# Ternary FFN weights prepared in eight pieces inside the group loop, Bitnet weights quantised during the FFN and attention stages

**Profile.** The page is one execution under the profiler, slowest core; times in us unless marked ns, Lnnn a source line. Parts: engine busy times, 40 slices in busy tenths (PEclk is TensorE's granted clock), DMA queues, the critical chain, the costliest instruction groups (busy, mean ns, idle before and its releaser), DMA issues. The chain is left out here.

```text
span 1213.6 us, 17333 instructions; the slowest of 8 cores (1207.8 to 1213.6 us)
## 1 busy us (share of the span) xinstructions
PE 998.7 (82%) x6750; PEld 741.5 (61%) x6750; DVE 941.9 (78%) x932; ACT 669.3 (55%) x1095; POOL 835.3 (69%) x481
## 2 busy tenths in 40 slices
PE   2334898999899899989999999999899956978224
PEld 0112676777677687767767776777687734946112
DVE  1894978997898799789979987997988715345886
ACT  2226657856865775587478658856965312312223
POOL 0244878987996898799879968987999901111610
PEclk8666999999999999999999999999999978977566
DMA  8206001301410140022004001300310107000000
GB/s 242 67 19 227 1 13 57 124 1 37 156 36 1 54 140 1 19 87 87 1 19 174 1 18 41 135 1 2 130 45 1 36 0 236 1 1 1 1 0 17
DMA packets 37905, 67.73 MB, mean 56 GB/s; under 512 B 21440, under 2 KB 28352, under 8 KB 32192
## 3 DMA queue, kind: packets, MB, share of 16 engines
q1 hardware_dynamic: 37824, 66.63, 16.9%
HBM read 61.12 MB, written 5.51 MB: 55 GB/s over the span
## 5 line engine op out<-in xcount | busy, mean ns | idle before, releaser
L873 POOL TENSOR_TENSOR m_h<-m_h,m_c_b 128x1024 f32<-128x1024 f32 x256 | 599.4, 2370 | 92.5 <-DVE m_h L965 92.5
L965 DVE TENSOR_TENSOR_SCAN m_h<-m_dA,m_bu 128x1024 f32<-128x1024 f32 x256 | 571.3, 2271 | 44.5 <-PE m_bu L455 38.6
L712 ACT ACTIVATE m_dA<-m_delta,m_a_neg 128x504 f32<-128x504 f32 x512 | 333.6, 708 | 60.1 <-DVE m_h L965 60.1
L455 PE MATMUL m_bu<-m_diag,m_duT 64*128 64x256 f32 x2048 | 272.1, 400 | 37.1 <-DVE m_h L965 36.9
L476 PEld LDWEIGHTS m_y<-m_ident,m_h 128*128 128x128 f32 x2048 | 231.6, 142 | 79.4 <-issue 62.0
L476 PE MATMUL m_y<-m_ident,m_h 128*128 128x128 f32 x2048 | 274.7, 278 | 0.9 <-POOL m_h L873 0.9
L455 PEld LDWEIGHTS m_bu<-m_diag,m_duT 64*128 64x128 f32 x2048 | 186.7, 189 | 93.1 <-DVE m_h L965 55.4
L894 POOL TENSOR_TENSOR m_diag<-m_ident,m_bT 128x1024 f32<-128x1024 f32 x32 | 61.5, 1923 | 18.1 <-ACT m_bT L756 18.1
L535 PE MATMUL m_bank_q<-m_w_in,m_xg 128*128 128x128 f32 x512 | 63.2, 277 | 1.7 <-DVE m_sz L1014 1.7
L535 PEld LDWEIGHTS m_bank_q<-m_w_in,m_xg 128*128 128x128 f32 x512 | 60.3, 193 | 2.6 <-DVE m_sz L1014 2.0
L619 PE MATMUL m_bank_q<-m_w_out,m_sz 128*128 128x256 f32 x256 | 60.4, 380 | 1.6 <-DVE m_xtok L1023 0.9
(11 more groups left out here) (294 smaller groups left out, 1313.2 us busy)
## 6 DMA issues: line engine op xcount, KB each, us to landing
m_c_b<-c_scr SPq DMA_DIRECT2D x32, 1024.0 KB, 6.3
m_xg<-in_xT SPq DMA_DIRECT2D x32, 128.0 KB, 2.7
m_xtok<-in_x SPq DMA_DIRECT2D x8, 512.0 KB, 7.1
m_cg<-in_cT SPq DMA_DIRECT2D x8, 512.0 KB, 5.9
w_ternary<-m_c_b SPq DMA_DIRECT2D x2, 1024.0 KB, 3.9
t_w<-w_ternary SPq DMA_DIRECT2D x2, 1024.0 KB, 14.1
b_tern<-w_quantised SPq DMA_DIRECT2D x1, 1536.0 KB, 11.1
m_w_in<-in_w_in SPq DMA_DIRECT2D x1, 1024.0 KB, 7.3
```

The source lines that it names most:

```text
L455: last = nc.tensor.matmul(out, duT[rows, k % 3, tau, :], diag[rows, (4 * j + nq) % DIAG_RING, tau], start=True, stop=True)
L712: nc.scalar.activation(dA[:, block_no % DA_RING, :, n, :, 1:], by_tile(delta[:, k % DELTA_RING, :])[:, :, :, 1:], ACT.Exp, scale=a_neg[:, ...
L873: nc.gpsimd.tensor_tensor(h[:, s % H_RING], h[:, s % H_RING], c_b[:, nq].rearrange("p n (h b t) -> p h b n t", h=2, t=P)[:, half], ALU.mul ...
L965: nc.vector.tensor_tensor_scan(h[:, s % H_RING].rearrange("p b n t -> p (b n t)"), dA[:, block_no % DA_RING, half * 2:half * 2 + 2].rearra ...
```

**Timings so far.**

| what | before |
|---|---|
| median time of 3 runs (lowest to highest) | 1216.05 us (1215.88 to 1217.62) |
| the profiled execution: its time, its span | 1215.38 us, 1213.6 us |
| spans of the eight cores | 1207.8 to 1213.6 us |
| PE busy | 998.7 us (82%) |
| VectorE (DVE) busy | 941.9 us (78%) |
| GpSimd (POOL) busy | 835.3 us (69%) |
| ScalarE (ACT) busy | 669.3 us (55%) |
| 0 to 90 us of the span: PE, DVE, ACT, POOL busy | 28.7, 57.9, 22.3, 22.9 us |
| 240 to 960 us: PE, DVE, ACT, POOL busy | 692.2, 627.7, 484.6, 636.8 us |

**Task.**

```python
# ternary FFN: groups of 64 weights share a scale (w_fc, w_proj: 1024 x 256 each)
wb = w.astype(jnp.bfloat16)
wg = wb.reshape(-1, group_size)
scale = jnp.clip(jnp.mean(jnp.abs(wg), axis=-1, keepdims=True), 1e-08, None)
q = jnp.clip(jnp.round(wg / scale), -1.0, 1.0)
qs = (q * scale).reshape(w.shape).astype(w.dtype)
return w + jax.lax.stop_gradient(qs - w)
...
# Bitnet FFN: one scale for a whole matrix (w_gate, w_up, w_down: 1024 x 256 each)
scale = jnp.mean(jnp.abs(w)) + EPS
wq = jnp.clip(jnp.round(w / scale), -1.0, 1.0)
```

**Patch.** The class that prepared all the weights in the prologue is gone. Its ternary half becomes `TernaryPieces`: w_fc and w_proj are cut in four pieces of 128x512 each, and piece k is loaded, rounded, scaled and quantised in slots of turn k, finished on GpSimd in turn k + 1, and stored. It has buffers of its own. The Bitnet half moves behind the scan: two raw matrices are loaded with the other late loads, the third one later; ScalarE sums magnitudes during tiles 0, 1 and 3 of the ternary FFN, and VectorE quantises in the FFN stage and in the last tile of attention. The load of w_in is split in two halves, the second of which joins the later loads, `a_neg` and `w_out` are prepared at slot 14 of the prologue instead of ahead of it, and GpSimd's memset of the first column of dA moves to the start of turn -1.

```diff
--- before.py
+++ after.py
-class PreparedWeights:
...
-    ACT_AT, PE_AT, DVE_FFN_AT, POOL_AT = (9, 12), (10, 16), (15, 23), (25, 44)
-    DVE_SUM_AT, PE_TOTAL_AT, DVE_TERNARY_AT = 28, 32, (36, 40, 44)
...
+class TernaryPieces:
+    N, PER = 512, KD * HID // 512
+    ACT_AT, PE_AT, DVE_HIGH_AT, DVE_LOW_AT, DVE_SCALE_AT, POOL_AT = (9, 10), 20, 20, 24, 28, (6, 8)
+    def __init__(self, sem, sb, io, w_dram):
...
+    def part(self, t, k):
+        return t[k // self.PER][:, k % self.PER * self.N:(k % self.PER + 1) * self.N]
+    def load(self, sp, k):
+        if k >= 2:
+            sp.wait_ge(self.stored[k % 2], 16 * (k // 2))
+        sp.dma_start(self.w[:, k % 2], self.part(self.srcs, k)).then_inc(self.w_in[k % 2], 16)
+    def store(self, sp, k):
+        sp.wait_ge(self.w_ready, k + 1)
+        sp.dma_start(self.part(self.dsts, k), self.w[:, k % 2]).then_inc(self.stored[k % 2], 16)
+    def act(self, act, nc, k, m):
+        if m == self.ACT_AT[0]:
+            if k == 0:
+                act.wait_ge(self.ones_in, 16)
+                nc.scalar.activation(self.ones_bd[:], self.ones_f, ACT.Copy).then_inc(self.rounded, 1)
+            act.wait_ge(self.w_in[k % 2], 16 * (k // 2 + 1))
+            if k:
+                act.wait_ge(self.w_ready, k)
+            nc.scalar.activation(self.mag, self.w[:, k % 2], ACT.Abs).then_inc(self.mag_ready, 1)
+        if m == self.ACT_AT[1]:
+            nc.scalar.activation(self.wb, self.w[:, k % 2], ACT.Copy).then_inc(self.rounded, 1)
+    def pe(self, pe, nc, k, m):
+        if m == self.PE_AT:
+            pe.wait_ge(self.mag_ready, k + 1)
+            pe.wait_ge(self.rounded, 1)
+            pe.wait_ge(self.zgated, 4 * k + 4)
+            nc.tensor.matmul(self.bank[:], self.ones_bd[:], self.mag, start=True, stop=True).then_inc(self.summed, 1)
+    def dve(self, dve, nc, k, m):
+        if m == self.DVE_HIGH_AT:
+            dve.wait_ge(self.summed, k + 1)
+            nc.vector.tensor_scalar(self.tsc, self.bank[:], 1.0 / 64.0, 1e-8, ALU.mult, ALU.max).then_inc(self.scale_ready, 1)
+            dve.wait_ge(self.scale_ready, k + 1)
+            dve.wait_ge(self.rounded, k + 2)
+            if k:
+                dve.wait_ge(self.diff_ready, k)
+            nc.vector.scalar_tensor_tensor(self.high, self.tsc, 257.0 / 512.0, self.wb, ALU.mult, ALU.is_lt).then_inc(self.high_ready, 1)
+        if m == self.DVE_LOW_AT:
+            nc.vector.scalar_tensor_tensor(self.low, self.tsc, -257.0 / 512.0, self.wb, ALU.mult, ALU.is_gt).then_inc(self.low_ready, 1)
+        if m == self.DVE_SCALE_AT:
+            dve.wait_ge(self.high_ready, k + 1)
+            dve.wait_ge(self.low_ready, k + 1)
+            nc.vector.tensor_tensor(self.high, self.high, self.low, ALU.subtract).then_inc(self.value_ready, 1)
+            dve.wait_ge(self.value_ready, k + 1)
+            nc.vector.tensor_tensor(self.high, self.high, self.tsc, ALU.mult).then_inc(self.tern_ready, 1)
+    def pool(self, pool, nc, k, m):
+        if m == self.POOL_AT[0]:
+            pool.wait_ge(self.tern_ready, k + 1)
+            nc.gpsimd.tensor_tensor(self.diff, self.high, self.w[:, k % 2], ALU.subtract).then_inc(self.diff_ready, 1)
+        if m == self.POOL_AT[1]:
+            pool.wait_ge(self.diff_ready, k + 1)
+            nc.gpsimd.tensor_tensor(self.w[:, k % 2], self.w[:, k % 2], self.diff, ALU.add).then_inc(self.w_ready, 1)
...
-                for dst, src in ((w_in[:], io["w_in"]), (conv_w[:], io["conv_w"]), (conv_b[:], io["conv_b"])):
+                for dst, src in ((w_in[:, :, 0:DI], io["w_in"][:, :, 0:DI]), (conv_w[:], io["conv_w"]), (conv_b[:], io["conv_b"])):
                     sp.dma_start(dst, src).then_inc(first_in, 16)
-                loads = [(a_neg[:], io["a_log"]), (d_skip[:], io["d_skip"]), (b_dt[:], io["b_dt"]), (ident[:], io["ident"]),
+                loads = [(w_in[:, :, DI:], io["w_in"][:, :, DI:]), (a_neg[:], io["a_log"]), (d_skip[:], io["d_skip"]), (b_dt[:], io["b_dt"]), (ident[:], io["ident"]),
                          (w_x[:], io["w_x"]), (w_dt[:], io["w_dt"]), (w_out[:], io["w_out"]), (w_h[:], io["w_h"]),
                          (b_out[:], io["b_out"].unsqueeze(0).broadcast_to([P, DM]))]
                 for dst, src in loads:
                     sp.dma_start(dst, src).then_inc(rest_in, 16)
-                weights.load(sp)
                 x_group(1)
-                weights.store(sp)
-                weights.free(sp)
+                sp.dma_start(ternary.ones_f, io["ones_bd"]).then_inc(ternary.ones_in, 16)
+                for k in range(2):
+                    ternary.load(sp, k)
...
+                    if 1 <= j <= NG:
+                        ternary.store(sp, j - 1)
+                    if 1 <= j < NG - 1:
+                        ternary.load(sp, j + 1)
...
                             pe.wait_ge(zgated, 4)
+                            pe.wait_ge(ternary.scale_ready, 1)
...
                                 pe.wait_ge(zgated, 4 * j + 4)
+                                pe.wait_ge(ternary.scale_ready, j + 1)
...
-                        weights.free(pe)
...
-                            weights.pe(pe, nc, 2 * m)
-                            weights.pe(pe, nc, 2 * m + 1)
+                        if 0 <= j < NG:
+                            ternary.pe(pe, nc, j, m)
...
-                act.wait_ge(rest_in, 16 * 9)
-                nc.scalar.activation(a_neg[:], a_neg[:], ACT.Exp).then_inc(a_exp, 1)
                 act.wait_ge(scaled, 2)
                 for j in range(-1, NG + 1):
                     g, i = j + 1, j - 1
                     for m in range(SLOTS):
                         s = SLOTS * j + m
+                        if j == -1 and m == A_EXP:
+                            act.wait_ge(rest_in, 16 * 10)
+                            nc.scalar.activation(a_neg[:], a_neg[:], ACT.Exp).then_inc(a_exp, 1)
                         if s == -2 * AHEAD:
-                            weights.free(act)
                             act.wait_ge(a_ready, 1)
...
-                            weights.act(act, nc, 2 * m)
-                            weights.act(act, nc, 2 * m + 1)
+                        if 0 <= j < NG:
+                            ternary.act(act, nc, j, m)
...
-                        weights.free(pool)
+                    if j == -1:
                         nc.gpsimd.memset(dA[:, :, :, :, :, 0:1].rearrange("p r s n q t -> p (r s n q) t"), 0.0).then_inc(zero_ready, 1)
...
-                        if j == -1:
-                            weights.pool(pool, nc, 2 * m)
-                            weights.pool(pool, nc, 2 * m + 1)
+                        if j >= 1:
+                            ternary.pool(pool, nc, j - 1, m)
...
-                dve.wait_ge(rest_in, 16 * 9)
-                nc.vector.tensor_scalar(w_out[:], w_out[:], 0.5, None, ALU.mult)
-                dve.wait_ge(a_exp, 1)
-                nc.vector.tensor_scalar(a_neg[:], a_neg[:], -1.0, None, ALU.mult).then_inc(a_ready, 1)
                 for j in range(-1, NG + 1):
                     g, i = j + 1, j - 1
-                    if j == 0:
-                        weights.free(dve)
                     for m in range(SLOTS):
                         s = SLOTS * j + m
+                        if j == -1 and m == A_EXP:
+                            dve.wait_ge(rest_in, 16 * 10)
+                            nc.vector.tensor_scalar(w_out[:], w_out[:], 0.5, None, ALU.mult)
+                            dve.wait_ge(a_exp, 1)
+                            nc.vector.tensor_scalar(a_neg[:], a_neg[:], -1.0, None, ALU.mult).then_inc(a_ready, 1)
...
-                            weights.dve(dve, nc, 2 * m, step)
-                            weights.dve(dve, nc, 2 * m + 1, step)
+                        if 0 <= j < NG:
+                            ternary.dve(dve, nc, j, m)
...
+                if q in (0, 1, 3):
+                    bit.quant_pe(pe, (0, 1, 3).index(q), a[0])
...
+                if q in (0, 1, 3):
+                    bit.quant_act(act, (0, 1, 3).index(q))
...
+                if q == 0:
+                    bit.quant_scale(dve, 0, a[0])
+                    bit.quant_below(dve, 0)
+                if q == 1:
+                    bit.quant_above(dve, 0)
+                    bit.quant_scale(dve, 1, a[0])
+                if q == 2:
+                    bit.quant_below(dve, 1)
         skewed(dve, NT, 4, work)
+        bit.quant_above(dve, 1)
+        bit.quant_scale(dve, 2, a[0])
...
+                if i == 0:
+                    pe.wait_ge(bit.scaled, 3)
...
+                if i == NT - 1:
+                    bit.quant_below(dve, 2)
+                    bit.quant_above(dve, 2)
...
+    def quant_clear(self):
+        self.nc.vector.memset(self.ones[:], 1.0).then_inc(self.ones_set, 1)
+    def quant_act(self, act, i):
+        act.wait_ge(self.raw_in[i], 16)
+        self.nc.scalar.activation(self.tern[:, i], self.raw[i], ACT.Abs, accum_out=self.asum[:, i:i + 1]).then_inc(self.abs_done, 1)
```

(104 more changed lines are left out.)

26 lines of the change are left out of this document (12 added, 14 removed).

**After the run.** Run time went down by 1.1%.

| what | before | after |
|---|---|---|
| median time | 1216.84 us (4 runs; 1216.05 us over the three of them that the ratio uses) | 1203.61 us (1201.73 to 1205.39, 4 runs) |
| ratio after to before | | 0.9894, 95% interval 0.9871 to 0.9916 |
| spans of the eight cores, profiled execution | 1207.8 to 1213.6 us | 1189.2 to 1202.6 us |

The change makes the kernel 1.06% faster, some 13 us.

What follows compares the result with a forecast made beforehand. The prediction took the kernel to be bound by chains through engines that run in program order. From 1216 us it took 52 for the prologue, added 20 for the loop and 6 after the scan: 1190 us, range 1170 to 1212.

Steps and rivals of the forecast that it cites:

- The prologue: Before the first scan: removing weight preparation from the first group's chain was to bring that scan forward, a gain of 52 us.
- The copy of bc: Halfway to the first scan: estimated at about 39 us instead of 75.20 us, by adding up the first group's own steps.
- the first scan at 64 us: End of the chain before the loop: the first scan was to start at about 64 us instead of 116.50 us.
- The loop: Added VectorE and GpSimd operations in each group of scans were to cost 2.5 us per group, 20 us in all.
- the compares may wait for GpSimd: Late in a turn, VectorE's two compares can meet GpSimd operations; each may wait 1 to 2 us.
- about half absorbed: Late in a turn, VectorE's idle time of 1.00 and 1.76 us was to take up about half.
- The part after the scan: Six added VectorE passes over 2048 columns, some 2.1 us each without a wait, were to cost 6 us.
- the first transpose waits for the third scale: At attention's start: this wait was named as part of the 6 us after the scan, without its own size.
- as forecast for idle time: In the ternary FFN: most of the six late VectorE passes were to fit in idle time.
- The sum: Whole kernel: 1216 - 52 + 20 + 6 = 1190 us; faster 0.88, within 0.2% 0.03, slower 0.09.

**Why the prediction was wrong in size.**

The main cause of the outcome: the kernel is 13 us faster because weight preparation left the prologue, which brings the first scan from 115.3 to 61.1 us. It is not 54 us faster because the loop (first to last scan) pays 31.6 us for the pieces and the part after it 9.0 us, 6.8 us of them at the entry to attention. The loop's price has two causes that hide each other: VectorE's four short passes per group (two compares, a subtract, a multiply), and a new wait of ScalarE for GpSimd ahead of its own two passes. With the four passes left out alone, the loop was 12.6 us shorter (read on six of the eight cores); with ScalarE's passes moved five slots later alone, 4.5 us; with both, 27.5 us. The four passes last 7.2 us together in a group, and 5.6 us of that stay when they work on 8 columns instead of 512: nearly all of that part is waiting for GpSimd operations under way, with which these passes end.

- **The prologue was forecast to give 52 us**, by adding up the first group's own chain. It gave 54.2 us. The copy of bc, a step halfway to the first scan, was estimated at 39 us and came at 35.8 us, and the first scan at 64 us and came at 61.1 us. The step held, read from the timelines; no run separates the weight preparation from the smaller moves beside it, of which the timelines show that the first matmul starts 2.0 us earlier and that the first scan no longer waits 3.5 us for GpSimd's memset.
- **The loop was forecast to pay 2.5 us per group, 20 us in all. This is the term that failed: it paid 31.6 us.** The forecast saw that the compares may wait for GpSimd and gave each 1 to 2 us, with about half absorbed. Two things in it were too small. It counted the waits of the two compares, but the subtract and the multiply waited as well: the multiply takes 2.48 us for what takes 0.43 us when GpSimd is idle. And the idle time of VectorE was taken as if it stood wherever the passes stand. It absorbed the second compare whole and about 1 us of the scale and the first compare, but at subtract and multiply there was none, and the scans came 2.7 to 3.6 us later there in groups 2 to 6. With the four passes left out and ScalarE's passes moved, the loop took 848.8 us, against 871.8 us with ScalarE's passes moved alone: 23.0 us for the four passes.
- **ScalarE's wait for GpSimd was not in the forecast at all.** At slot 9 ScalarE stood until GpSimd had finished the previous piece, 45 us in six turns on one core. Moving its two passes five slots later alone made the loop 4.5 us shorter (two executions of one and the same loop differed by 1.3 us). With the four VectorE passes already out, the same move made it 16.2 us shorter, read on six of the eight cores.
- **The first and the last group were taken to be like the others.** They paid 6.9 and 6.7 us; with both causes removed they still pay 1.8 and 2.7 us, and what that is was not tried.
- **The part after the scan was forecast at 6 us and paid 9.0 us.** Attention's entry is 6.8 us of it, most of it by a wait that the forecast named but sized too small: the first transpose waits for the third scale. With that wait alone removed, the entry was 4.8 us shorter and the kernel took 1198.6 us instead of 1203.6 us. Part of the 4.8 us is TensorE's clock, which no term held: after 5.70 us of idle time its next four matmuls ran at a granted clock of 0.50 and took 2.85 to 2.93 us, and with the wait removed they took 1.56 us on seven of the eight cores. One of VectorE's passes over 2048 columns, 2.35 us, stays on the path at attention's entry. The ternary FFN up to its last norm, with three such passes, paid 0.8 us, as forecast for idle time.
- **The sum** with measured terms is -54.2 + 31.6 + 9.0 = -13.6 us, where -26 us was forecast. The direction of each term was right, and so was what the forecast said of the compares; the waits of the subtract and the multiply and the wait of ScalarE were in no term. The loop's size was off by 11.6 us and the late part by 3 us, and a prologue better by 2 us did not make up for it.

The Trainium skill, "SBUF — State Buffer", section "Who interferes with whom", says that a VectorE instruction with two SBUF inputs contends with a GpSimd instruction that reads SBUF, and that the second to issue is blocked until the first has finished. All four passes read two SBUF tensors, and the trace agrees: eight columns took 2.29 us and ended with GpSimd's operation. The scale, which reads PSUM, took 0.67 us beside the same GpSimd operations. One measurement differs from that sentence, and here the measurement decides: with the subtract and the multiply moved to slot 2 of the next turn, a subtract of 128x512 did not get its turn when the operation it met had ended, and waited for three more that ran back to back, 7.15 us in all. That kernel took 1233.5 us, more than before the change.

**What to carry to other kernels.**

Work that is moved from a prologue into a full loop is not priced by its own length. Where the other engine of a shared port is nearly always busy, each short pass can cost what remains of that engine's run of ready operations, however little it does: count such passes first and their columns second. Giving them operands that avoid the meeting, or putting them where the other engine is idle and not where their own engine is, should help; neither was tried here. And look at every wait that moved work brings with it: a buffer that is freed by one slow engine, or a PSUM bank that the next stage writes first, can cost as much as the work.
